# Token halves in interleaved order, early ungated units, and reciprocals through logarithm and exponential

**Profiler page.** One profiled execution on the slowest core, in us unless ns is written; L12 is line 12 of the kernel. 1 busy time (PEld: TensorE's weight loads), 2 busy tenths in 40 slices (PEclk: granted clock), 3 DMA queues, 4 the chain that ended last, 5 costly groups with the idle time before them and its releaser, 6 DMA issues. The chain is left out here.

```text
span 696.7 us, 10086 instructions
## 1 busy us (share of the span) xinstructions
PE 582.1 (84%) x2549; PEld 425.9 (61%) x2564; DVE 533.1 (77%) x984; ACT 264.8 (38%) x558; POOL 334.9 (48%) x339
## 2 busy tenths in 40 slices
PE   0675589987988898699989998798999989999980
PEld 0454233355766666455547447798898879878860
DVE  5999899977999997469996711686787767767738
ACT  5200400043232234322234112676676666656620
POOL 3530276513867650368840476275565437433430
PEclk9996699987999999799997999899999999999995
DMA  8990010011011101011112293599999999999634
GB/s 287 341 340 4 0 31 30 31 45 46 24 45 32 36 23 46 0 31 38 39 32 105 76 299 123 170 300 292 297 300 292 282 303 301 281 284 278 173 122 180
DMA packets 63497, 103.80 MB, mean 149 GB/s; under 512 B 10309, under 2 KB 35722, under 8 KB 63320
## 3 DMA queue, kind: packets, MB, share of 16 engines
q1 hardware_dynamic: 45032, 82.24, 38.5%
q10 hardware_dynamic: 12512, 12.44, 6.6%
q0 software_dynamic: 5904, 8.56, 3.8%
HBM read 81.18 MB, written 29.74 MB: 159 GB/s over the span
## 5 line engine op out<-in xcount | busy, mean ns | idle before, releaser
L988 POOL DMA_INDIRECT y_out<-scanbuf,arena x91 | 118.1, 1298 | 119.3 <-ACT scanbuf L846 90.8
L1349 DVE TENSOR_TENSOR w_lo<-arena,w_hi 128x704 fp32r<-128x704 f32 x91 | 81.5, 895 | 55.7 <-ACT w_hi L817 55.4
L1063 DVE TENSOR_TENSOR_SCAN scanbuf<-decay,arena 128x256 f32<-128x256 f32 (+1 forms) x128 | 109.1, 907 | 0.0
L817 ACT CAST w_hi<-arena 128x704 fp32r<-128x704 f32 x91 | 71.1, 782 | 27.2 <-DMA arena<-in_w 24.4
L625 PE MATMUL ps_acc<-w_hi,xg_hi 128*128 128x352 f32 x182 | 67.4, 370 | 11.0 <-DVE w_lo L1349 9.1
L625 PE MATMUL ps_acc<-w_lo,xg_hi 128*128 128x352 f32 x182 | 59.8, 328 | 0.0
L625 PE MATMUL ps_acc<-w_hi,xg_lo 128*128 128x352 f32 x182 | 59.6, 327 | 0.0
L457 PE MATMUL ps_acc<-work,wring 128*128 128x512 f32 x128 | 57.6, 594 | 0.6 <-issue 0.6
L1078 DVE RECIPROCAL scanbuf<-scanbuf 128x256 f32<-128x256 f32 x32 | 55.8, 1745 | 0.6
L643 PE MATMUL ps_w<-arena,hT 88*128 88x256 f32 x184 | 48.2, 384 | 0.6 <-issue 0.6
L643 PE MATMUL ps_m<-arena,hT 88*128 88x256 f32 x180 | 46.3, 379 | 0.6 <-issue 0.6
(11 more groups left out here) (208 smaller groups left out, 1356.7 us busy)
## 6 DMA issues: line engine op xcount, KB each, us to landing
arena<-in_w SPq DMA_DIRECT2D x91, 352.0 KB
arena<-in_w SPq DMA_DIRECT2D x91, 160.0 KB
xs<-zrow SPq DMA_DIRECT2D x4, 3036.0 KB, 23.3
arena<-xs ACTq DMA_DIRECT2D x46, 264.0 KB, 7.1
wring<-in_w_l SPq DMA_DIRECT2D x11, 384.0 KB, 3.2
arena<-y_out SPq DMA_DIRECT2D x8, 512.0 KB, 6.5
wring<-in_w_l SPq DMA_DIRECT2D x10, 256.0 KB, 2.7
arena<-in_w_sh SPq DMA_DIRECT2D x1, 2304.0 KB, 8.7
```

The lines of the kernel that those rows point to most:

```text
L817: nc.scalar.copy(w13_hi[:, r % 2, :], w13[r]).then_inc(wt_hi, 1)
L988: nc.gpsimd.indirect_dma_start(y_out, bass.IndirectOffsetOnAxis(ap=xg[:, j % XRING, C:C + 1].bitcast(I32), axis=0), o3[:, j % ORING, :], N ...
L1063: v.tensor_tensor_scan(out, dec, seg(src, s), 0.0, ALU.mult, ALU.add).then_inc(scan_step, 1)
L1349: v.tensor_tensor(w13_lo[:, r % 2, :], w13[r], w13_hi[:, r % 2, :].bitcast(F32), ALU.subtract).then_inc(wt_lo, 1)
```

**Old kernel.**

| | us |
|---|---|
| median of the timed runs | 700.63 |
| profiled execution | 698.5 |
| its span | 696.7 |
| TensorE busy | 582.1 (84%) |
| VectorE busy | 533.1 (77%) |
| ScalarE busy | 264.8 (38%) |
| GpSimd busy | 334.9 (48%) |

**Computes.**

```python
ek = exp(min(k, 30)); ekv = ek * v           # the same for all layers
nf, df = scan(ekv, ek); nb, db = scan(ekv, ek, reverse=True)   # a = a * decay + e
euk = exp(min(u + k, 30))
y = sigmoid(x) * (nf + nb - ekv + euk * v) / max(df + db - ek + euk, 1e-8) * (0.8 + 0.2 * tf)

ffn_0: 8 experts of one 256x256 matrix, the two best by softmax of the two best logits, plus bias
ffn_1: silu(y Wg) * (y Wu) Wd, 8 experts of width 176, two best, with a limit of tokens per expert
ffn_2: gelu(y w1 + b1) w2 + b2, 8 experts of width 128, two best; plus a shared expert of width 256
ffn_3: 60 experts of width 176, four best, dispatched in tiles of 128 tokens; plus a gated shared expert
```

**Patch.** The first and last two chunks of each of layers 0 to 2 run as half 0, half 0, half 1, half 1. Each router works by halves, and so does the routing of layers 0 and 2; their two gates come from ScalarE's sigmoid. At the entry of layer 1 the gate and up products of four units are computed before the gates exist and kept; in layer 2 the two chunks of the shared expert, which has no gate, come first. The residual and the input of the next layer are formed by halves.

The mix takes two forward scans, a scaling by ScalarE, and two backward scans over the scaled results, which give the sum of both directions. In layers 0 and 1 the reciprocal is exp(-ln(d)) on ScalarE and one Newton step in two VectorE operations; layers 2 and 3 keep the VectorE reciprocal. GpSimd does three operations a segment where it did six, and forms the arguments of three of the four exponentials in place of VectorE. Scans, quotients and gate products are placed anew, and loops are unrolled.

```diff
+AHEAD1 = 4
+SHARED2 = 4
+FIRST2 = [E, E + 1] + list(range(E))
+def unit_order(n):
+    inner = [(j, h) for j in range(2, n - 2) for h in range(2)]
+    return [(0, 0), (1, 0), (0, 1), (1, 1)] + inner + [(n - 2, 0), (n - 1, 0), (n - 2, 1), (n - 1, 1)]
+SUMS = 3
+NOWS = 1
...
+            router(1, routers[:, 1], E, 0, logit_bank[0])
+            gate1(0)
+            router(1, routers[:, 1], E, 1, logit_bank[1])
+            up1(0)
+            gate1(1)
+            up1(1)
...
+            for q in range(2, AHEAD1):
+                gate1(q)
+                up1(q)
+            turn_gates(1, 0)
+            turn_gates(1, 1)
+            pe.wait_ge(gT_ready, 4)
+            spread1(0)
+            gate1(AHEAD1)
+            up1(AHEAD1)
+            for q in range(1, AHEAD1 + 1):
+                spread1(q)
+                down1(q - 1)
...
+            router(2, routers[:, 2], E, 0, logit_bank[0])
+            gate2(0)
+            router(2, routers[:, 2], E, 1, logit_bank[1])
+            for q in range(1, SHARED2):
+                gate2(q)
+                down2(q - 1)
+            turn_gates(2, 0)
+            turn_gates(2, 1)
+            for q in range(SHARED2, 2 * f2.n):
+                gate2(q)
+                j, h = f2.order[q]
+                if q == SHARED2:
+                    pe.wait_ge(gT_ready, 5)
+                elif q == SHARED2 + 1:
+                    pe.wait_ge(gT_ready, 6)
+                spread(f2, q, FIRST2[j] + (E + CH1), h, SHARED2)
+                down2(q - 1)
+                if q == SHARED2:
+                    for hh in range(2):
+                        add_bias(2, 1, hh, False)
...
+            def scale(l, s, par):
+                act.wait_ge(fwd_step, 2 * (SEGS * l + s) + 2)
+                fn(fwd[:, par, :, 0:T - 1], fwd[:, par, :, 0:T - 1], ACT.Copy,
+                   scale=gain[:, l, bass.ds(s, 1)]).then_inc(scaled, 1)
...
+            def seed_of(l, s):
+                g = SEGS * l + s
+                act.wait_ge(den_ready, g + 1)
+                fn(seed[:, s % 2, :], rden[:, s % 2, :], ACT.Ln).then_inc(seeded, 1)
+                act.wait_ge(seeded, 2 * g + 1)
+                fn(seed[:, s % 2, :], seed[:, s % 2, :], ACT.Exp, scale=-1.0).then_inc(seeded, 1)
...
+            act.wait_ge(gain_ready, 1)
+            scale(0, 0, 0)
+            for s in range(SEGS):
+                if s + 1 < SEGS:
+                    scale(0, s + 1, (s + 1) % 2)
+                seed_of(0, s)
+                if s == 3:
+                    exp_euk(1)
+                elif s in (5, 6):
+                    exp_euk(s - 3)
...
+            def forward(l, s, par):
                 g = SEGS * l + s
+                if not (isinstance(s, int) and g < 2):
+                    dve.wait_ge(back_step, 2 * g - 2)
+                dec = decay[:, l, bass.ds(s, 1)].to_broadcast([P, T])
+                for side, src in enumerate((ekv, ek)):
+                    v.tensor_tensor_scan(fwd[:, par, side, :], dec, seg(src, s), 0.0,
+                                         ALU.mult, ALU.add).then_inc(fwd_step, 1)
+            def backward(l, s, par, between=None):
+                g = SEGS * l + s
+                if l == 0 and s >= 2:
+                    dve.wait_ge(sum0, s - 1)
+                elif l:
+                    dve.wait_ge(m_step, QUOT * (g - 1))
+                dve.wait_ge(scaled, g + 1)
+                dec = decay[:, l, bass.ds(s, 1)].to_broadcast([P, T])
+                for side in range(2):
+                    v.tensor_tensor_scan(both[:, par, side, ::-1], dec, fwd[:, par, side, ::-1], 0.0,
+                                         ALU.mult, ALU.add).then_inc(back_step, 1)
+                    if side == 0 and between is not None:
+                        between()
+            def terms_of(l, s):
                 if l:
-                    dve.wait_ge(m_step, QUOT * (g - 1))
-                dec = decay[:, l, bass.ds(s, 1)].to_broadcast([P, T])
-                for n, (out, src) in enumerate(((nf[:, par, :], ekv), (nb[:, par, ::-1], ekvr),
-                                                (df[:, par, :], ek), (db[:, par, ::-1], ekr))):
-                    if n == 2 and between is not None:
-                        between()
-                    v.tensor_tensor_scan(out, dec, seg(src, s), 0.0, ALU.mult, ALU.add).then_inc(scan_step, 1)
-            def quotient(l, s, par, between=None):
+                    return both[:, s % 2, 0, :], both[:, s % 2, 1, :]
+                return ps_mix(s)[:, 0:T], ps_mix(s)[:, T:2 * T]
+            def below(l, s):
                 g = SEGS * l + s
                 if l:
                     dve.wait_ge(sum_step, NOWS * SEGS + SUMS * (g - SEGS + 1))
-                    above, below = nf[:, par, :], df[:, par, :]
                 else:
                     dve.wait_ge(sum0, s + 1)
-                    above, below = ps_mix(s, par)[:, 0:T], ps_mix(s, par)[:, T:2 * T]
+                if g >= 2:
+                    dve.wait_ge(m_step, QUOT * (g - 1))
+                v.tensor_scalar(rden[:, s % 2, :], terms_of(l, s)[1], 1e-8, None, ALU.max).then_inc(den_ready, 1)
+            def divided(l, s):
+                g, par = SEGS * l + s, s % 2
+                dve.wait_ge(seeded, 2 * g + 2)
+                dve.wait_ge(den_ready, g + 1)
+                v.tensor_tensor(rden[:, par, :], rden[:, par, :], seed[:, par, :], ALU.mult).then_inc(m_step, 1)
+                dve.wait_ge(m_step, QUOT * g + 1)
+                v.scalar_tensor_tensor(rden[:, par, :], rden[:, par, :], 2.0, seed[:, par, :],
+                                       ALU.subtract, ALU.mult).then_inc(m_step, 1)
+                dve.wait_ge(m_step, QUOT * g + 2)
+                v.scalar_tensor_tensor(seg(mix, s), terms_of(l, s)[0], tfneg8[:, s:s + 1], rden[:, par, :],
+                                       ALU.mult, ALU.mult).then_inc(m_step, 1)
...
+            forward(0, 0, 0)
+            for s in range(SEGS + 2):
+                if s == 1:
+                    dve.wait_ge(ekv_ready, 1)
+                if s + 1 < SEGS:
+                    forward(0, s + 1, (s + 1) % 2)
+                if s < SEGS:
+                    backward(0, s, s % 2)
+                if 0 <= s - 2:
+                    divided(0, s - 2)
+                if 0 <= s - 1 < SEGS:
+                    below(0, s - 1)
...
+            def x_add(prev, h):
+                dve.wait_ge(prev.h_used, prev.half_done(h))
+                for c in range(KC):
+                    v.tensor_tensor(quarter(xT, c, h), quarter(xT, c, h), quarter(ps_acc, c, h),
+                                    ALU.add).then_inc(x_upd, 1)
...
+            route_top2(0, 0, 2)
+            route_top2(0, 1, 4)
+            forward(1, 0, 0)
+            for q, (e, h) in enumerate(f0.order):
+                dve.wait_ge(f0.w_done, q + 1)
+                if q >= 2:
+                    dve.wait_ge(f0.h_used, q - 1)
+                v.tensor_tensor(hid0[:, q % 2, :, :], yT[:, :, h * HALF:(h + 1) * HALF],
+                                ps_w[:, :].unsqueeze(1).broadcast_to([P, KC, HALF]), ALU.mult).then_inc(f0.h_ready, 1)
+                s = q // 2
+                if q == 2 * f0.n - 1:
+                    x_add(f0, 0)
+                if q % 2:
+                    if s >= 1:
+                        divided(1, s - 1)
+                    below(1, s)
                 else:
-                    for j in range(f.n):
-                        body(j, j % 2)
-            input_of(1, f0)
-            dve.wait_ge(lg_done, 2)
-            link(v.tensor_copy(lg[:, :, 0:E], ps_m[:, 0:TT * E].rearrange("p (k e) -> p k e", e=E)))
-            top8(lg[:, :, 0:E])
-            softmax_in(E, 2)
-            top8_index(lg[:, :, 0:E])
-            one_hots(2, E, lambda ins: ins.then_inc(rank_in, 1))
-            softmax_out(E, 2, 3, 2)
+                    if s + 1 < SEGS:
+                        forward(1, s + 1, (s + 1) % 2)
+                    backward(1, s, s % 2)
+            divided(1, SEGS - 1)
+            y_mult(1, 0)
+            x_add(f0, 1)
```

More of the change, by code:

```diff
@@ L90, in build @@
         decay = sb("decay", [P, LAYERS, SEGS])
+        rise = sb("rise", [P, LAYERS, SEGS])
+        gain = sb("gain", [P, LAYERS, SEGS])
         scanbuf = sb("scanbuf", [P, 5 * 2 * T])
-        nf, nb, df, db, rden = [scanbuf[:, n * 2 * T:(n + 1) * 2 * T].rearrange("p (a t) -> p a t", t=T)
-                                for n in range(5)]
-        now_d = sb("now_d", [P, T])
+        fwd, both = [scanbuf[:, n * 4 * T:(n + 1) * 4 * T].rearrange("p (a s t) -> p a s t", s=2, t=T) for n in range(2)]
+        rden = scanbuf[:, 8 * T:10 * T].rearrange("p (a t) -> p a t", t=T)
         now_n = sb("now_n", [P, T])
+        seed = sb("seed", [P, 2, T])
+        tfneg8 = sb("tfneg8", [P, SEGS])
         routers = sb("routers", [P, 3, KC, E])
@@ L384, in _, with router @@
             pe.wait_ge(in_ident, 16)
[L386 to L390, removed]
+            def router(l, w, n, half, bank):
```

(249 more changed lines are left out.)

624 lines of the change are left out of this document (234 added, 390 removed).

**Effect.** Run time went up by 1.2%.

The changed kernel takes 707.8 us (703.07 to 710.89, 10 runs) beside 699.5 us for the kernel before on the same chip: a ratio of 1.0116, with an interval of 1.0088 to 1.0144. It is slower by 8 us, where 661 us was forecast.

A forecast was written before the change was run, and what follows sets the result against it. VectorE bounds layer 0's mix and mid-layer 1, routing waits the entries of layers 1 and 2, TensorE and VectorE mid-layer 2. Savings of 6 to 7, 2, 4, 9, 14 and 4 sum to 40 us, giving 661 us, range 644 to 680.

The forecast's parts named there:

- The reciprocal: Layer 0's mix: each of eight segments loses a 1745 ns reciprocal, gains two 484 ns operations; 6 to 7 us saved.
- a chance of one in three at 16 us: Layer 0's mix: if every logarithm/exponential switch loads a table, a stall of some 2 us a segment, 16 us; one in three.
- slow case of 712 us: Layers 0 and 1 mixes: table loads fully on the path, 41 us, early units gaining little; about 712 us; slower: 0.07.
- Routing by halves and layer 0's units: Layer 0: matmuls begin some 4 us earlier; layer 1's reciprocal saving, under those matmuls, counts 2 us.
- of the roughly 12 us wait about 9 come back: Entry of layer 1: four gate and up units run while VectorE routes; about 9 of roughly 12 us saved.
- the wait and a part of the stretch behind it go, about 14 us: Entry of layer 2: four shared-expert units need no gate or VectorE product; about 14 us saved.
- Halves first at the ends of the layers: Ends of layers 0, 1 and 2: adding half 0 first saves about 4 us.

**Why the prediction was wrong.**

**The main cause.** The kernel got slower because the reciprocals of layer 0's mix went to ScalarE. That stage now ends at 73.0 us instead of 62.1. With VectorE's reciprocal put back in layer 0 alone, it ends at 59.9 us and the kernel takes 694.9 us instead of 707.8; with VectorE's reciprocals in layers 0 and 1 and the three large exponentials behind the mix, the kernel takes 690.6 us, 1.5% faster than before the change. So the reciprocal half of the change, with the exponentials that stand between its seeds, costs 17 us (707.8 - 690.6), and what is left of the change gains 9 to 10, most of it in layer 0: its mix ends 2.3 us earlier than before the change, and routing and units behind it take 6.3 us less.

The miss is wider than that. A gain of 39.5 us was forecast, and the span grew by 8.2. Of these 47.7 us, 17.4 lie in layer 0's mix (6.5 to be gained, 10.9 lost), 15.0 in layer 1 (9 to be gained, 6.0 lost) and 14.4 in layer 2 (14 to be gained, 0.4 lost). By the mix alone the kernel would have come to some 678 us (661 + 17.4, an estimate), still inside the range; the early units of layers 1 and 2 were to bring 23 us and brought none.

**The reciprocal: "each segment loses 1745 ns and gains two small operations, 6 to 7 us in all".** The work was priced rightly: VectorE's busy time in the stage fell from 45.94 to 37.16 us. What failed is the step from VectorE's work to the stage's length. VectorE had been busy 45.94 of 47 us: it waited for nobody. The change puts two ScalarE hops into each segment, a scaling and a seed, in one ordered queue, and VectorE then waits 13.8 us for the one and 5.7 us for the other. ScalarE's queue holds, per segment, two table loads of 1283 ns, two activations of 0.42 us and the scaling of 0.70 us. Neither load has a use: with one table set that serves both functions, 4 loads take the place of the 32 alternating ones of the two layers, the mix ends at 63.7 us, and the kernel takes 699.9 us. The prediction had this as a chance of one in three at 16 us; the seeds cost 13 us against VectorE's reciprocal (73.0 to 59.9), of which the loads are 9.3. The chance, not the size, was wrong. The prediction did not see the second part: three exponentials of 1.9 us stand between the seeds in the same queue. With them behind the mix, it ends 4.2 us earlier and the kernel takes 703.2 us. The two parts overlap and can't be added. The prediction's slow case of 712 us lies near the measured time by luck: it had 41 us of loads on the path in both layers, and without them the kernel is 7.9 us faster.

The Trainium skill, page "ScalarE: Activation LUTs", section "Table sets: the hidden batching unit", says that a logarithm followed by an exponential needs one load, since one set holds both. The trace of the change doesn't agree: it has 16 loads ahead of the logarithms and 16 ahead of the exponentials. It agrees once that set is asked for by name: 4 loads in place of 32.

**Routing by halves and layer 0's units: "some 4 us earlier, and 2 us".** The 4 us held: the first product of the units comes 17.6 us after the end of the mix (90.57 - 73.00) instead of 21.6 (83.69 - 62.12). The 2 us, which were to come from layer 1's reciprocals on ScalarE, came by luck: between first and last matmul the units take 62.3 us where they took 64.6, but with VectorE's reciprocals in that mix they take 62.3 us too, and two kernels that keep the seeds there take 64.1 (VectorE's reciprocal in layer 0 alone) and 64.5 (late exponentials).

**Layer 1: "of the roughly 12 us wait about 9 come back".** It took 133.2 us instead of 127.2. The step that failed is the overlap: four early units were to run in the shadow of the routing, and the routing was taken to last as long as before. It lasts 8.1 us longer. In the kernel before, VectorE casts the finished gates 16.3 us after the layer's start:

```profile
164.59 0.20 DVE L1012 CAST g<-gates 128x72 bf16<-128x72 f32 x1
```

In the kernel after, it does so after 24.4 us. Two lines of TensorE come first, the router of the second half and a small product that the routing needs, then three of VectorE:

```profile
162.20 3.42 PE L418 MATMUL ps_m<-routers,yT 128*128 128x8 f32 x16
172.20 0.29 PE L535 MATMUL ps_m<-oh,tri 128*128 128x64 bf16 x4
...
165.66 0.39 DVE L1265 MAX8 mx<-ps_m 128x8 f32<-128x8 f32 x4 [4.52 <-PE ps_m L418]
172.47 0.69 DVE L1377 TENSOR_TENSOR arena<-work,ps_u 128x512 f32<-128x512 f32 x1 [3.29 <-PE ps_u L493]
177.26 0.20 DVE L1125 CAST g<-gates 128x72 bf16<-128x72 f32 x1
```

The router of the second half stands in TensorE's program behind an early unit's gate product, and VectorE waits 4.52 us for it. The small product stands behind the whole of the second early unit and starts at 172.20. VectorE, whose program has a product of that unit ahead of the rest of the routing, waits 3.29 us up to 172.47. The two waits are 7.8 of the 8.1 us. Most of this time TensorE has the lower clock level (next but one section).

What the entry loses isn't made up later, for once the next mix is woven in, VectorE sets the pace. A pair of units then takes 10.7 us, before and after, and VectorE, the third busy number, works 10.21 and 10.04 us of it:

```profile
196.65:207.39 10.74, 9.59 (x40) 6.70 (x39) 10.21 (x14) 3.03 (x6) 7.02 (x8) 1.00 0.11 37
...
216.69:227.40 10.71, 9.85 (x40) 6.62 (x39) 10.04 (x15) 3.64 (x7) 5.43 (x5) 1.00 0.13 37
```

A second, unread reciprocal in each of the 16 quotients of layers 2 and 3 made layers 1 and 2 longer by 10.1 and 11.0 us. Over the whole layer VectorE's busy time is 109.40 us before and 108.53 after; its idle time rose from 17.8 us (127.19 - 109.40) to 24.6 us (133.16 - 108.53).

How the 6 us divide isn't settled. In two of the experiments TensorE came back to the higher clock level sooner; there the gates came after 20.2 and 20.4 us, and the layer took 128.9 and 130.0 us. With one unit ahead and not four, and the next mix woven in two pairs earlier, the gates came after 19.6 us, but TensorE stood idle and stayed at the lower level longer, and the layer took 135.7 us. No run takes away the early units alone.

**Layer 2: "the wait and a part of the stretch behind it go, about 14 us".** It took 87.5 us instead of 87.1. The four ungated units do spare VectorE four products, but the first gated product comes at 313.7 us, 27.7 us after the layer's start, where it came 16.0 us after it (291.5). VectorE's busy time is 70.95 us after 71.11 before. It is the same error as in layer 1: the early units were taken to leave the routing as it was. Here the delay lies in ScalarE's queue. Two lines of ScalarE come first, then two of VectorE:

```profile
297.68 1.28 ACT L769 ACT_TABLE_LOAD   x1
311.69 0.40 ACT L793 CAST w_hi<-wring 128x256 fp32r<-128x256 f32 x1 [3.78 <-DMA wring<-in_w_l]
...
299.73 0.29 DVE L1295 TENSOR_TENSOR r<-oh,small 128x32 f32<-128x32 bf16 x2 [5.28 <-ACT small L770]
313.69 0.69 DVE L1461 TENSOR_TENSOR work<-work,ps_w 128x512 f32<-128x512 f32 x1 [7.36 <-ACT work L827]
```

VectorE's routing waits 5.28 us for the sigmoid of the gates, which stands behind the activations of two early units and a table load. Later ScalarE's copies of the turned gates, and the activation of the first gated unit behind them, stand behind the split of a matrix that waited 3.78 us for a transfer, and VectorE waits 7.36 us. What each of these waits is worth for the layer no run shows.

**Halves first at the ends of the layers: "about 4 us".** Not shown. What follows layer 2 is 2.7 us shorter (331.4 us instead of 334.1), but in the six experiments, which keep this order, it took 329.2 to 333.9 us, so executions with the same order scatter by more than that. At the ends of layers 0 and 1 it can't be told apart from the rest.

Of the sum of 40 us, then, only the 4 us of the earlier start of layer 0's units came as they were reasoned.

**What to carry to other kernels.**

Work taken off the busiest engine shortens a stage only if that engine still waits for nobody: count the hops it gains, and everything that stands in the other engine's ordered queue ahead of each reply. Two activation functions in alternation cost a table load each here (32 loads of 1283 ns) until one set that holds both was named. Work that is put into another engine's wait isn't free either: it stands in the ordered queues ahead of what ends the wait. Here the gates of layer 1 came 8.1 us later behind the early units, so the place to check is what the awaited chain itself finds ahead of it.

**What the runs showed of the hardware.**

At the entry of layer 1 TensorE's granted clock falls to 0.50 (the 1.2 GHz level). In the kernel after, TensorE was busy 1.46 of the four us from 153 us on, still at 1.00, before it fell. How long it stays there differed between kernels with the same order of matmuls. In the kernel after (TensorE's busy us, granted clock, DMA):

```profile
157.00:161.00 4.00, 2.14 (x9) 0.53 0.00 0
161.00:165.00 4.00, 4.00 (x18) 0.50 0.00 0
165.00:169.00 4.00, 4.00 (x11) 0.50 0.41 132
169.00:173.00 4.00, 4.00 (x18) 0.77 0.17 65
```

and with one table set for logarithm and exponential:

```profile
148.00:152.00 4.00, 3.04 (x9) 0.57 0.00 0
152.00:156.00 4.00, 4.00 (x26) 1.00 0.00 0
```

Layer 1 took 133.2 us in the first and 128.9 in the second. With VectorE's reciprocals in layers 0 and 1 and late exponentials the stretch was short too (130.0 us); with VectorE's reciprocal in layer 0 alone and with late exponentials alone it was long (133.2, 133.3). The two with the short stretch are those without alternating table loads in layer 1's mix: there TensorE was idle for 1.4 and 1.6 us between the last product of layer 0 and the router of layer 1, in the others for 2.7 us. That the loads are the cause isn't shown: each kernel has one trace, and the execution traced with one table set took 693.8 us where that kernel's median is 699.9. With one early unit in layer 1:

```profile
165.00:169.00 4.00, 3.85 (x15) 0.50 0.37 102
169.00:173.00 4.00, 0.00 (x0) 0.50 0.24 94
173.00:177.00 4.00, 2.12 (x10) 0.50 0.00 0
177.00:181.00 4.00, 4.00 (x11) 0.50 0.00 0
181.00:185.00 4.00, 4.00 (x18) 0.93 0.00 0
```

TensorE stands idle from about 169 to 173 us, has the lower level until about 181 us, and the layer took 135.7 us. So keeping TensorE busy over the routing may be worth some microseconds through the clock, beside what the order gains; no run separates the two.
